# The U product of a cross-attention kernel, from one fp32 product to six split products of an fp32r high and low part

## The edit

The probabilities and the ctx blocks are each split into a high part (rounded by ScalarE) and a low part (subtracted by GpSimd), and U is the sum of high x high, low x high and high x low over both steps b. GpSimd forms the low part of one U chunk of a pair where it formed two, VectorE of three where it formed two. Epsilon is added by a tensor-tensor operation with a constant tile. The orders of all engines, the PSUM banks and the number of idle warm-up products at the end are laid out anew; each projection waits for other bank releases than before. The ctx block loads are issued ahead of the moves of the thirds of U, and the staging tiles of the weights share memory with the probabilities.

```diff
-LATE = (3, 2, 0, 1, 5, 7)
-SOON = (6, 4)
...
-U_BANK = ((4, 3, 0, 1), (2, 4, 3, 1))
-HIGH = ((0, 1, 3, 2), (1, 3, 0, 2))
-LOW_DVE = ((0, 1), (1, 0))
-WHOLE = (3, 2)
-X_BANK, C_BANK, ROWS_BANK = 1, 1, 2
+PROJ = (2, 3, 0, 1, 4, 7, 6, 5)
+PROJ_BANK = (3, 2, 0, 1, 0, 0, 2, 1)
+
+
+U_BANK = ((1, 3, 2, 4), (1, 0, 3, 2))
+HIGH = (1, 2, 0, 3)
+LOW_DVE = (1, 2, 0)
+WHOLE = 3
+X_BANK, C_BANK, ROWS_BANK = 4, 4, 0
...
             def move_thirds(g, r):
-                wait(sp, u_lo_dve[r], g, 2, 2)
-                wait(sp, u_lo_pool[r], g, 2, 2)
+                wait(sp, u_lo_pool[r], g, 1, 1)
+
+                sp.sem_inc(move_begun, 1)
+                wait(sp, u_lo_dve[r], g, 3, 3)
                 v = u_sb[g.parity][:, :, :, r * P128:(r + 1) * P128].bitcast(F32)
                 v = v.rearrange("p a (q j) t -> p (a q) j t", j=4)
...
             def next_blocks(g):
 
-                for c in range(CHUNKS):
-                    wait(sp, u_done[c], g, 2, -2)
-                load_blocks(g)
+                n = number(sp, g)
+                wait(sp, c_lo_done, g, 1, -1)
+                load_blocks(g, n)
...
@@ -303,18 +304,18 @@
                     sp.wait_ge(o_stored[g.parity], g.it * 16 + 16 * (g.off // 2))
 
             def turn(n):
+                at(n, 6, load_residual)
+                if n.fixed is None or n.fixed >= 5:
+                    at(n, 3, next_blocks)
                 at(n, 6, move_thirds, 0)
-                if n.fixed is None or n.fixed >= 6:
-                    at(n, 4, next_blocks)
-                at(n, 6, move_thirds, 1)
                 if n.fixed is None or n.fixed >= 2:
                     at(n, 0, next_keys)
-                if n.fixed == 4:
-                    move_b()
-                at(n, 7, store)
-                at(n, 6, load_residual)
                 if n.fixed is None or n.fixed >= 1:
                     at(n, -1, next_x)
+                if n.fixed == 5:
+                    move_b()
+                at(n, 6, move_thirds, 1)
+                at(n, 7, store)
...
-            def u_low(g, r, c):
-                wait(pool, u_all_done[r], g, 2, WHOLE.index(c) + 1)
-                wait(pool, u_hi_done[r], g, CHUNKS, HIGH[r].index(c) + 1)
-                nc.gpsimd.tensor_tensor(u_chunk(u_lo, g, r, c), u_all[c - 2][:, :].rearrange("p (h q) -> p h q", q=BLK),
-                                        u_chunk(u_hi, g, r, c).bitcast(F32), ALU.subtract).then_inc(u_lo_pool[r], 1)
+            def blocks_low(g):
+                wait(pool, c_hi_done, g, 1, 1)
+                nc.gpsimd.tensor_tensor(c_lo[g.parity][:, :, :, :], c_blk[g.parity][:, :, :, :],
+                                        c_hi[g.parity][:, :, :, :].bitcast(F32), ALU.subtract).then_inc(c_lo_done, 1)
+
+            def probs_low(g, r):
+                wait(pool, p_hi_done[r], g, 1, 1)
+                nc.gpsimd.tensor_tensor(p_lo[r][:, :, :, :], p_t[r][:, :, :, :], p_hi[r][:, :, :, :].bitcast(F32),
+                                        ALU.subtract).then_inc(p_lo_done[r], 1)
+
+            def u_low(g, r):
+                wait(pool, u_all_done[r], g, 1, 1)
+                wait(pool, u_hi_done[r], g, CHUNKS, HIGH.index(WHOLE) + 1)
+                nc.gpsimd.tensor_tensor(u_chunk(u_lo, g, r, WHOLE), u_all[:, :].rearrange("p (h q) -> p h q", q=BLK),
+                                        u_chunk(u_hi, g, r, WHOLE).bitcast(F32), ALU.subtract
+                                        ).then_inc(u_lo_pool[r], 1)
...
             def turn(n):
-                at(n, 3, queries_low)
-                at(n, 6, u_low, 0, 2)
-                at(n, 5, scale, 0)
-                at(n, 6, u_low, 1, 3)
-                at(n, 6, u_low, 1, 2)
-                at(n, 2, queries_high)
                 at(n, 1, norm_root)
+                at(n, 6, u_low, 0)
                 at(n, 5, scale, 1)
                 at(n, 1, norm_scale)
-                at(n, 5, u_low, 0, 3)
+                at(n, 6, u_low, 1)
+                at(n, 5, probs_low, 0)
+                at(n, 4, scale, 0)
+                at(n, 1, queries_high)
+                at(n, 5, probs_low, 1)
+                at(n, 4, blocks_low)
+                at(n, 1, queries_low)
...
-            def u_whole(g, r, c):
-                wait(act, u_done[c], g, 2, r + 1)
-
-                wait(act, u_lo_pool[1 - r], g, 2, 2 * (r - 1) + WHOLE.index(c) + 1)
-                nc.scalar.activation(u_all[c - 2][:, :], ps_r[0:DC, U_BANK[r][c], :], ACT.Copy
-                                     ).then_inc(u_all_done[r], 1)
+            def u_whole(g, r):
+                wait(act, u_done[WHOLE], g, 2, r + 1)
+
+                wait(act, u_lo_pool[1 - r], g, 1, r)
+                nc.scalar.activation(u_all[:, :], ps_r[0:DC, U_BANK[r][WHOLE], :], ACT.Copy).then_inc(u_all_done[r], 1)
+
+            def blocks_high(g):
+                if g.it is None:
+                    act.wait_ge(c_blk_in[g.parity], 128 * (g.off // 2 + 1))
+                else:
+                    act.wait_ge(c_blk_in[g.parity], g.it * 128 + 128 * (g.off // 2 + 1))
+
+                for c in range(CHUNKS):
+                    wait(act, u_done[c], g, 2, -2)
+                nc.scalar.activation(c_hi[g.parity][:, :, :, :], c_blk[g.parity][:, :, :, :], ACT.Copy
+                                     ).then_inc(c_hi_done, 1)
+
+            def probs_high(g, r):
+                wait(act, pt_done[r], g, 1, 1)
+
+                for c in range(CHUNKS):
+                    wait(act, u_done[c], g, 2, r - 1)
+                nc.scalar.activation(p_hi[r][:, :, :, :], p_t[r][:, :, :, :], ACT.Copy).then_inc(p_hi_done[r], 1)
...
@@ -440,41 +471,42 @@
             act.wait_ge(par_in, 32)
 
             def turn(n):
+                at(n, 6, u_high, 0, 2)
+                at(n, 6, u_high, 0, 0)
+                at(n, 5, blocks_high)
+                if n.fixed in (4, 5):
+                    b_high(2 * n.fixed - 7)
+                at(n, 3, projected, 5)
+                at(n, 4, exponential, 0)
+                at(n, 6, u_whole, 0)
+                at(n, 6, u_high, 0, 3)
                 at(n, 6, u_high, 1, 1)
+                at(n, 6, u_high, 1, 2)
+                at(n, 6, u_high, 1, 0)
+                at(n, 2, keys_high)
+                at(n, 6, u_whole, 1)
                 at(n, 6, u_high, 1, 3)
-                at(n, 6, u_high, 1, 0)
-                at(n, 6, u_whole, 1, 2)
-                at(n, 6, u_high, 1, 2)
+                at(n, 5, probs_high, 0)
+                at(n, 2, projected, 2)
+                at(n, 2, projected, 3)
+                at(n, 2, projected, 0)
+                at(n, 2, projected, 1)
                 at(n, 7, output)
-                at(n, 3, projected, 3)
-                at(n, 2, queries_all)
-                at(n, 3, projected, 2)
-                at(n, 3, projected, 0)
-                at(n, 3, projected, 1)
-                at(n, 2, keys_high)
-                at(n, 3, projected, 5)
-                at(n, 3, projected, 7)
+                at(n, 2, projected, 4)
                 if n.fixed in (3, 4):
                     b_high(2 * n.fixed - 6)
-                at(n, 4, exponential, 0)
-                at(n, 5, u_high, 0, 0)
+                at(n, 1, queries_all)
+                at(n, 2, projected, 7)
+                at(n, 2, projected, 6)
+                at(n, 4, exponential, 1)
+                at(n, 5, probs_high, 1)
                 at(n, 5, u_high, 0, 1)
-                at(n, 5, u_whole, 0, 3)
-                at(n, 5, u_high, 0, 3)
-                at(n, 2, projected, 6)
-                at(n, 2, projected, 4)
...
                 for t in range(GP):
                     nc.vector.bn_aggr(meanvar[:, t, :], stats[:, t, :]).then_inc(meanvar_done, 1)
                 wait(dve, meanvar_done, g, GP, GP)
-                nc.vector.tensor_scalar(var_eps[:, :], meanvar[:, :, 1], EPS, None, ALU.add).then_inc(var_done, 1)
+                nc.vector.tensor_tensor(var_eps[:, :], meanvar[:, :, 1], eps[:, :], ALU.add).then_inc(var_done, 1)
 
...
+                wait(dve, p_lo_done[r], g, 1, 0)
                 nc.vector.transpose(p_t[r][:, :, :, :].rearrange("p b h q -> p h b q"),
                                     probs(g, r)[:, :, :].rearrange("p h (b k) -> p h b k", k=BLK)
                                     ).then_inc(pt_done[r], 1)
 
...
@@ -566,31 +599,33 @@
                                         ).then_inc(wq_lo_done, 1)
 
             def turn(n):
-                at(n, 1, norm_ready)
-                at(n, 5, row_sum, 1)
-                at(n, 1, norm_aggregate)
                 if n.fixed == 1:
                     weights_low()
+                at(n, 4, subtract, 1)
+                at(n, 5, inverse, 1)
+                if n.fixed in (4, 5):
+                    b_low(2 * n.fixed - 7)
+                at(n, 5, blocks, 0)
                 at(n, 6, u_low, 1, 1)
+                at(n, 6, u_low, 1, 2)
                 at(n, 6, u_low, 1, 0)
-                at(n, 4, maximum, 0)
```

(214 more changed lines are left out.)

16 lines of the change are left out of this document (3 added, 13 removed).

## The computation

```python
x: (128, 64, 128)   ctx: (128, 64, 96)   16 heads of 64, float32 throughout
h = layernorm(x) * gamma + beta
Q = (h @ Wq) by heads;  K = (ctx @ Wk) by heads;  V = (ctx @ Wv) by heads
attn = softmax(einsum("bihd,bjhd->bhij", Q, K), axis=-1) * 64 ** -0.5
vals = einsum("bhij,bjhd->bihd", attn, V).reshape(B, 64, 1024)
out = x + vals @ Wo + bo
```

## Where the time went without the edit

| what | value |
|---|---|
| median of three runs | 601.53 us |
| the profiled execution's own time | 600.24 us |
| its span | 598.3 us |
| TensorE busy | 572.4 us (96%) |
| VectorE busy | 458.6 us (77%) |
| ScalarE busy | 441.7 us (74%) |
| GpSimd busy | 398.1 us (67%) |
| adding epsilon, VectorE, 128x2 elements | 32 times 723 ns |
| share of TensorE in the chain that ended last | 85% |

### Profiler output for the unedited kernel

The page is one execution under the profiler, slowest core; times in us unless marked ns, Lnnn a source line. Parts: engine busy times, 40 slices in busy tenths (PEclk is TensorE's granted clock), DMA queues, the critical chain, the costliest instruction groups (busy, mean ns, idle before and its releaser), DMA issues.

```text
span 598.3 us, 21784 instructions
## 1 busy us (share of the span) xinstructions
PE 572.4 (96%) x8154; PEld 473.6 (79%) x8154; DVE 458.6 (77%) x682; ACT 441.7 (74%) x813; POOL 398.1 (67%) x360
## 2 busy tenths in 40 slices
PE   6988999999999999999999999999999999999796
PEld 6976877787887778788777878877788888777566
DVE  2488887787888778788877878887787888778841
ACT  3768777777877777787777778777777787777551
POOL 4447667667867766786676678667666876755641
PEclk9999999999999999999999999999999999999999
DMA  6122343344323334432333443233344333323432
GB/s 180 42 52 61 80 95 86 84 100 99 75 65 90 84 81 99 99 79 66 87 87 76 99 99 81 68 84 90 72 99 99 81 75 74 79 63 79 101 83 53
DMA packets 110259, 49.94 MB, mean 83 GB/s; under 512 B 34384, under 2 KB 109904, under 8 KB 110224
## 3 DMA queue, kind: packets, MB, share of 16 engines
q1 hardware_dynamic: 109648, 48.93, 34.4%
q10 hardware_dynamic: 576, 0.53, 0.3%
HBM read 19.66 MB, written 4.19 MB: 40 GB/s over the span
## 4 chain that ended last, share of the span: by engine, by line
PE 85%; DMA 3%; SPq 3%; issue 2%; ACT 2%; DVE 2%; POOL 1%; POOLq 0%; ACTq 0%
PE ps_r L709 19%; PE ps_s L679 11%; PE ps_r L600 11%; PE ps_r L601 10%; PE ps_r L602 10%; PE ps_o L600 8%; PE ps_o L601 7%; PE ps_o L602 7%; DMA u_sb<-u_sb 2%; SPq L272 2%; ACT u_sb L407 1%; SPq L240 1%; PE ps_r L611 1%; PE ps_r L621 1%; PE ps_r L736 1%
## 5 line engine op out<-in xcount | busy, mean ns | idle before, releaser
L364 POOL TENSOR_TENSOR u_sb<-u_all,u_sb 96x512 fp32r<-96x512 f32 x128 | 164.3, 1285 | 135.0 <-ACT u_sb L407 134.9
L407 ACT ACTIVATE u_sb<-ps_r 96x512 fp32r<-96x512 f32 x256 | 143.0, 599 | 56.6 <-PE ps_r L709 56.6
L709 PE MATMUL ps_r<-p_t,c_blk 32*96 32x512 f32 x1024 | 126.2, 606 | 7.9 <-issue 5.7
L357 POOL TENSOR_TENSOR p_sb<-p_sb,rowinv 128x1024 f32<-128x1024 f32 x64 | 121.6, 1899 | 9.1 <-DVE rowinv L525 7.0
L600 PE MATMUL ps_o<-u_sb,b_hi 128*128 128x256 f32 x384 | 114.3, 298 | 3.9 <-DMA u_sb<-u_sb 3.9
L601 PE MATMUL ps_o<-u_sb,b_hi 128*128 128x256 f32 x384 | 108.4, 282 | 0.0
L602 PE MATMUL ps_o<-u_sb,b_lo 128*128 128x256 f32 x384 | 108.2, 282 | 0.0
L510 DVE TENSOR_REDUCE rowmax<-ps_s 128x16 f32<-128x1024 f32 x64 | 77.8, 1215 | 27.8 <-PE ps_s L679 27.8
L538 DVE TENSOR_TENSOR u_sb<-ps_r,u_sb 96x512 fp32r<-96x512 f32 x128 | 82.3, 679 | 20.0 <-ACT u_sb L407 20.0
L413 ACT ACTIVATE u_all<-ps_r 96x512 f32<-96x512 f32 x128 | 76.7, 599 | 24.5 <-PE ps_r L709 24.5
L679 PEld LDWEIGHTS ps_s<-k_sb,q_sb 64*64 64x64 f32 x4096 | 65.6, 135 | 30.6 <-issue 26.4
(11 more groups left out here) (57 smaller groups left out, 1088.7 us busy)
## 6 DMA issues: line engine op xcount, KB each, us to landing
u_sb<-u_sb SPq DMA_DIRECT2D x192, 128.0 KB, 2.4
c_blk<-in_ctx SPq DMA_DIRECT2D x256, 24.0 KB, 1.7
x_in<-in_x SPq DMA_DIRECT2D x32, 128.0 KB, 2.2
x_res<-in_x SPq DMA_DIRECT2D x32, 128.0 KB, 2.4
out_x<-x_res SPq DMA_DIRECT2D x32, 128.0 KB, 2.1
c_t<-in_ctx SPq DMA_DIRECT2D x32, 96.0 KB, 2.4
wq_sb<-in_L_xattn_Wq ACTq DMA_DIRECT2D x1, 512.0 KB, 4.3
wo_sb<-in_L_xattn_Wo SPq DMA_DIRECT2D x1, 512.0 KB, 8.6
```

Source lines behind the costliest of these rows:

```text
L357: nc.gpsimd.tensor_tensor(probs(g, r)[:, :, :], probs(g, r)[:, :, :], rowinv[r][:, :].unsqueeze(2).to_broadcast([P128, HEADS, NK]), ALU.mu ...
L364: nc.gpsimd.tensor_tensor(u_chunk(u_lo, g, r, c), u_all[c - 2][:, :].rearrange("p (h q) -> p h q", q=BLK), u_chunk(u_hi, g, r, c).bitcast( ...
L407: nc.scalar.activation(u_chunk(u_hi, g, r, c), u_bank(r, c), ACT.Copy).then_inc(u_hi_done[r], 1)
L709: last = nc.tensor.matmul(ps_r[0:DC, U_BANK[r][c], :], c_blk[g.parity][rows, r, b, :], p_t[r][rows, b, :, :], start=(b == 0), stop=(b == 1))
```

## Expected

TensorE was taken to bound the kernel: 601.5 us, less 30 us from faster U products over 32 groups, plus 7 us (6 for waits, 1 for the longer chain at the end), gives 578 us, range 568 to 598.

## Timing with the edit

Slower: a run takes 4.2% more time than it did.

The changed kernel took 626.05 us (median of four runs, 623.13 to 628.03) against 600.52 us of the kernel before, a ratio of 1.042 with a 95% interval of 1.037 to 1.047. It is slower by 25.5 us where 578 us were forecast.

What follows compares the result with a forecast made beforehand.

Steps and rivals of the forecast that it cites:

- VectorE at 15.1 us a turn: VectorE in the middle turns: two remainders of 0.68 us gained, some 0.5 us lost at epsilon, about 15.1 us.
- loses some 0.5 us at epsilon: VectorE's addition of epsilon, each turn: the changed kernel was to save some 0.5 us there.
- 1.5 was forecast: Each U product on TensorE: six rounds of fp32r matmuls, four row blocks side by side, about 1.5 us with the start.
- 0.94 less 0.2 for waits: TensorE, each turn: two U products save 0.94 us; waits from fixed orders and shared banks take back 0.2 us.
- not twice 1.97: The two U products of a turn before the change: each was taken as 1.97 us on TensorE.
- products that don't overlap: Rival, U products on TensorE: 5.5 us each, or 2.8 at half overlap, kernel about 655 us; slower outcomes together 0.14.
- GpSimd at 17.5 us a turn: Milder rival: GpSimd with its waits needs 17.5 us a turn, kernel about 606 us; slower outcomes together 0.14.
- 2.40 and 1.00 us as estimated: GpSimd's new remainders, each turn: 2.4 us for two of 1,024 elements together with one of 384 at 1.0 us.
- allowed 1 us for a longer chain at the end: End of the kernel: the longer chain was to add 1 us in all.
- a gain of 23.5 us: Whole kernel: from 601.5 us, 30 us saved and 7 us added, to 578 us.

## Review

### Why the prediction was wrong

**The main cause: an operation of two elements that bound VectorE.** With fixed orders, the small addition of epsilon on VectorE now starts 1.1 to 1.3 us into GpSimd's new subtraction that makes the low part of the probabilities (2.40 us), and ends only with the scaling behind it (1.9 us): 2.97 us a turn instead of 0.79, both medians. VectorE is then busy 98.9 of 100 us and sets a turn of 17.55 us. With this operation left out the kernel took 600.13 us instead of 626.05 and a turn 16.40 us, so it costs 26 us. The step of the prediction that failed is the one that put VectorE at 15.1 us a turn because it "loses some 0.5 us at epsilon": the 0.72 us of the kernel before were taken for the cost of the old form, when they were mostly a wait for GpSimd, and the wait grew by 2.2 us instead of going away. The new form alone, in the kernel before, left the median at 0.78 us and the time at 601.94 us; the old form put back in the changed kernel had 3.0 us and 626.29 us. With the fp32 U product put back and GpSimd's subtraction gone, the operation lasted 1.86 us, from the start of the scaling to its end. The trace of before already had the sign: 0.75 us for two elements, ending within 0.02 us of the end of a GpSimd instruction, where the shortest of the same operation took 0.168 us.

The Trainium skill, "SBUF — State Buffer", section "Who interferes with whom", says that a VectorE instruction in a mode that uses both ports, or with two SBUF inputs beside a GpSimd instruction that reads SBUF, contends with GpSimd for a shared port pair, and that the pair is an exclusive lock held for a whole instruction. That the operation ends where a GpSimd instruction ends agrees, to 0.04 us in both forms. By that rule the operation would have ended with the subtraction at 338.23 us if it got the pair next; it ended at 340.12, with the next instruction. Here the measurement decides: the wait can reach over the end of one GpSimd instruction into the next, and once, in the old form, it reached over two such ends. Where the operation started during the scaling, it ended with the scaling, though another GpSimd instruction followed at once (0.75 and 1.86 us). Why the following one went ahead in one case and not in the other was not tried; that the port pair makes the wait is inferred from the ends.

**The gain on TensorE came out as forecast, in part by luck.** Four row blocks do run side by side in fp32r: a product takes 1.56 to 1.60 us with epsilon left out, where 1.5 was forecast, and the turn falls by 0.93 us (17.41 to 16.48 on average over 24 turns), where 0.94 less 0.2 for waits was forecast. But the products give only 0.70 of it: the two of a turn took 1.97 and 1.90 us before, not twice 1.97, and take 1.56 and 1.60 now. The rest is TensorE's standing of 0.19 or 0.33 us ahead of the first U product of a turn, which is gone with the new orders; the prediction did not count on it and expected more waits instead. The two errors cancel. The two ways named for the other side, products that don't overlap and GpSimd at 17.5 us a turn, did not happen. GpSimd's new operations took 2.40 and 1.00 us as estimated. With the epsilon operation left out GpSimd was busy 94.5 of 100 us and still not the bound, for TensorE was busy 100 of 100 us.

**The start was left out of the sum.** The prediction allowed 1 us for a longer chain at the end and nothing for the start. This is the second step that failed. Even without the epsilon operation the first output comes at 93.56 us instead of 70.68, and the kernel ends at 600 and not below 578 us. The new stages put the projections of a group and its scores ahead by up to a turn, and the first U product starts 17 us later. It started as late with the fp32 U product put back, so the longer chain through high and low parts is not the reason. The traces show three shares, of which only the last was tried by itself, and that in part. Before the first U product TensorE now runs seven more projections (6 matmuls each, 0.12 us apart, 5.0 us in all) and two more scores (1.09 us each), 7 us together. It stands longer: in the changed kernel twice 2.08 us ahead of a product that makes B, for VectorE's low part of the one before, and twice 0.78 us ahead of scores, for ScalarE's copy. And the clock falls: after such gaps matmuls of 0.28 us take 0.41, which is TensorE on the lower of its two levels (1.2 instead of 2.4 GHz) for part of the stretch, a mean of 0.85 and 0.89 in the stretches from 20 and 40 us. With idle products, matmuls whose result nothing reads, in those gaps and epsilon left out it stayed at 1.00 from 20 to 60 us, and the kernel took 596.46 instead of 600.13 us: the clock cost 4 to 5 us there. How the other 18 us or so divide between the added work and the waits was not tried.

**What was brought forward is not given back at the end.** From group 24's output to that of group 31, the last, the changed kernel takes 105.7 us and the kernel before 106.0, although its projections are earlier by up to a turn; with epsilon left out it takes 104.1 us. The chain of waits with epsilon left out shows a serial part in these turns:

```profile
568.02 1.27 POOL u_sb L377
569.29 2.31 POOL p_lo L371
571.74 2.88 PE ps_r L747 x24
```

GpSimd finishes a low part of U (L377) and then that of the probabilities (L371) while TensorE waits; it does so twice in these turns, 4.1 us together. The U product behind takes 2.88 us instead of 1.6, and the clock shows why: it was granted 0.52 over these 2.88 us, close to the lower level. In the same trace the clock was 0.77 and 0.89 from 540 and from 560 us, where the kernel before had 1.00:

```profile
540.00:560.00 20.00, 15.02 (x158) 11.41 (x148) 14.52 (x21) 12.68 (x22) 16.15 (x9) 0.77 0.32 78
560.00:580.00 20.00, 16.36 (x150) 13.46 (x152) 7.21 (x12) 8.37 (x16) 11.36 (x7) 0.89 0.23 54
```

That these waits and this clock keep the end from shortening was read from the trace and not tried: no run changed the end alone.

In sum, of the 48 us between 578 and 626, 26 are the epsilon operation, measured by leaving it out. The other 22 are about the loss at the start: with epsilon left out, the profiled execution loses 22.9 us to the first output, gains 22.4 in the 24 turns and 1.8 at the end, and so takes what the kernel before takes, where the prediction had a gain of 23.5 us.

### What to carry to other kernels

Before moving or retyping a tiny VectorE operation, compare its longest, median and shortest duration in the trace: here a spread of 0.17 to 0.79 us on two elements was a wait, and the end of a GpSimd instruction within a few hundredths of a microsecond, turn after turn, named the engine. When work moves to GpSimd, such an operation can pay by what GpSimd runs at that moment. A place in a gap of GpSimd, or another engine, suggests itself; neither was tried here. In a kernel of 39 turns in which stages are moved ahead, work out the time to the first output and the end anew, and look at the granted clock in both; here the start cost as much as the whole gain in the middle (22.9 against 22.4 us).

### What was not expected of the hardware

- A VectorE addition of two elements a partition lasted 2.97 us (median), the rest of one GpSimd instruction and the whole of the next, and 0.16 us at its shortest; in the other form, with one SBUF input, 3.0 us and 0.17.
- Twenty-four fp32r matmuls with 32 rows and 512 columns, on four row blocks, took 1.56 to 1.60 us: less than the 16 records of the fp32 product, 1.90 to 1.97 us, in spite of three times the products.
- Gaps of 2.08 and 0.78 us on TensorE, a few microseconds apart, had a granted clock of 0.85 and 0.89 over the 20 us stretches that hold them, and gaps like them 0.80 and 0.78 with epsilon left out; 12 and 5 idle products in the gaps kept it at 1.00. At the end, behind a wait of some 2 us, one U product ran at 0.52 and took 2.88 us instead of 1.6.
